# A state-space mixer in a four-layer Trainium2 kernel: y computed transposed with x stationary, D as a diagonal product, the RMS scale moved behind the output projection

### What is the reference?

```python
h = (x - mu) * rsqrt(var + 1e-06) * ln_w + ln_b
zxbcdt = h @ W_in
z = zxbcdt[..., :256]
xs = silu(zxbcdt[..., 256:512])
Bc = silu(zxbcdt[..., 512:544]); Cc = silu(zxbcdt[..., 544:576])
dt = softplus(zxbcdt[..., -4:] + dt_bias)
Bc, Cc = (_rope(Bc), _rope(Cc))
...                       # chunked scan; each of 4 heads of 64: y = (C B^T * decay) (x dt)
y = (Yd + Yo) + xh * D[None, None, :, None]
y = y * silu(z)
y = y * rsqrt(mean(y * y, -1) + 1e-06) * rms_w
return x + y @ W_out      # x here is already layer-normalised, and the caller adds x again
```

### What does the change do?

y is now computed with channels on the partitions: the 64 columns of x of a head are stationary and M (256 or 128 columns) moves, two heads filling the two halves of the output's partitions. The step dt is multiplied into M, in eight instructions with a scale for each partition, instead of into x. D is a matmul with a diagonal matrix that adds into the same PSUM bank. The gate is one multiplication on 512 columns. The gated y goes into the output projection unscaled; its squares are taken on ScalarE and summed by a matmul with a column of ones, and the RMS scale is applied to the projected rows in the residual sum. The products of the mask with the decays move from GpSimd to ScalarE. z is projected transposed. The order of the steps is new, the largest lag falls from 3 to 2, and there are 18 slots. The diff is cut to its core; the projections, the rotation and the steps of softplus keep their work, with other banks and waits, and the softplus has 16 dependent steps where it had 18.

```diff
         def pool_s_rstd(pool, b):
+            s, v = S["s_rstd"], b.n * 9
             pool.wait_ge(S["s_moments"], b.n * 2 + 2)
-            rstd_chain(pool, S["s_rstd"], b.n * 7, mv[:, 0:2, 1], rs, 2, True)
+            rstd_chain(pool, s, v, mv[:, 0:2, 1], rs, 2, True)
+            pool.tensor_scalar(rs[:, 7, 0:2], rs[:, 1, 0:2], 1.0, None, ALU.add).then_inc(s, 1)
+            pool.tensor_tensor(rs[:, 7, 2:4], mv[:, 0:2, 0], rs[:, 1, 0:2], ALU.mult).then_inc(s, 1)
 
         def dve_s_norm(dve, b):
 
-            dve.wait_ge(S["s_rstd"], b.n * 7 + 7)
+            dve.wait_ge(S["s_rstd"], b.n * 9 + 9)
             wait(dve, S["s_xT"], b.n)
-            for r, o in ((6, 0), (1, NT)):
-                for t in range(NT):
-                    dve.tensor_scalar(XN[:, (o + t) * P:(o + t + 1) * P], X[:, xtile(b, t)], mv[:, t, 0:1],
-                                      rs[:, r, t:t + 1], ALU.subtract, ALU.mult).then_inc(S["s_normed"], 1)
-            dve.wait_ge(S["s_normed"], b.n * 5 + 4)
-            dve.tensor_tensor(X[:, xcols(b)], X[:, xcols(b)], XN[:, NT * P:2 * NT * P],
-                              ALU.add).then_inc(S["s_normed"], 1)
+            for t in range(NT):
+                dve.tensor_scalar(XN[:, t * P:(t + 1) * P], X[:, xtile(b, t)], mv[:, t, 0:1],
+                                  rs[:, 6, t:t + 1], ALU.subtract, ALU.mult).then_inc(S["s_normed"], 1)
...
-        def pool_s_xd(pool, b):
-
-            pool.wait_ge(S["s_silu"], b.n * 2 + 2)
...
+        def act_s_r(act, b):
+
+            act.wait_ge(S["s_dt"], b.n * DT_STEPS + DT_STEPS)
+            wait(act, S["s_seg"], b.n * 3)
             for dst, t, cols, n in ((R0, 0, slice(0, T), T), (R1, 1, slice(T, T + P), P)):
-                settle(pool)
-                pool.tensor_tensor(dst.rearrange("p (h t) -> p h t", h=MH),
-                                   W["c_upto"][:, cols].unsqueeze(1).broadcast_to([P, MH, n]),
-                                   AD[:, b.m, t * MH:(t + 1) * MH].unsqueeze(2).broadcast_to([P, MH, n]),
-                                   ALU.mult).then_inc(S["s_r"], 1)
+                for h in range(MH):
+                    act.activation(dst[:, h * n:(h + 1) * n], W["c_upto"][:, cols], ACT.Identity,
+                                   scale=AD[:, b.m, t * MH + h:t * MH + h + 1]).then_inc(S["s_r"], 1)
...
         def dve_s_m(dve, b):
-            dve.wait_ge(S["s_l"], b.n * 3 + 3)
+
             dve.wait_ge(S["s_gm"], b.n + 1)
+            dve.wait_ge(S["s_dt"], b.n * DT_STEPS + 15)
             wait(dve, S["s_y"], b.n)
-            for dst, src, cols, n in ((M0, L0, slice(0, T), T), (M1, L1, slice(T, T + P), P)):
-                heads = lambda ap: ap.rearrange("p (h t) -> p h t", h=MH)
-                dve.tensor_tensor(heads(dst), heads(src), GM[:, b.m, cols].unsqueeze(1).broadcast_to([P, MH, n]),
-                                  ALU.mult).then_inc(S["s_m"], 1)
+            for dst, src, t, cols, n in ((M0, L0, 0, slice(0, T), T), (M1, L1, 1, slice(T, T + P), P)):
+                dve.wait_ge(S["s_l"], b.n * 3 + 2 + t)
+                for h in range(MH):
+                    dve.scalar_tensor_tensor(dst[:, h * n:(h + 1) * n], src[:, h * n:(h + 1) * n],
+                                             DTV[:, b.m, t * MH + h:t * MH + h + 1], GM[:, b.m, cols],
+                                             ALU.mult, ALU.mult).then_inc(S["s_m"], 1)
 
         def pe_s_y(pe, b):
-            pe.wait_ge(S["s_m"], b.n * 2 + 2)
-            pe.wait_ge(S["s_xd"], b.n * 4 + 2)
-            for h in range(MH):
-                pe.matmul(bank[3][:, h * MP:(h + 1) * MP], M0[:, h * T:h * T + P], XD[:, b.m, 0, h * MP:(h + 1) * MP],
-                          start=(h == 0), stop=True, skip_group_check=True)
-            for h in range(MH):
-                dst = bank[4][:, h * MP:(h + 1) * MP]
-                pe.matmul(dst, M0[:, h * T + P:(h + 1) * T], XD[:, b.m, 0, h * MP:(h + 1) * MP],
-                          start=(h == 0), stop=False, skip_group_check=True)
-                mm = pe.matmul(dst, M1[:, h * P:(h + 1) * P], XD[:, b.m, 1, h * MP:(h + 1) * MP],
-                               start=False, stop=True, skip_group_check=True)
+
+            pe.wait_ge(S["s_m"], (b.n + 1) * 2 * MH)
+            pe.wait_ge(S["s_silu_x"], b.n + 1)
+            pe.wait_ge(S["s_const"], MH + 2)
+            wait(pe, S["s_gate"], b.n)
+            for k in range(2):
+                rows = lambda i: slice(i * MP, (i + 1) * MP)
+                at = lambda t: slice(k * T + t * P, k * T + (t + 1) * P)
+                sx = lambda t, i: SX[:, b.m, t, (2 * k + i) * MP:(2 * k + i + 1) * MP]
+                for i in range(2):
+                    h = 2 * k + i
+                    pe.matmul(bank[YM_BANK][rows(i), k * T:(k + 1) * T], sx(0, i), M0[:, h * T:(h + 1) * T],
+                              start=True, stop=False, skip_group_check=True)
+                for i in range(2):
+                    h = 2 * k + i
+                    pe.matmul(bank[YM_BANK][rows(i), at(1)], sx(1, i), M1[:, h * P:(h + 1) * P],
+                              start=False, stop=False, skip_group_check=True)
+                for t in range(NT):
+                    for i in range(2):
+                        mm = pe.matmul(bank[YM_BANK][rows(i), at(t)], sx(t, i), DID[:, 2 * k + i, :],
...
         def dve_s_gate(dve, b):
 
             dve.wait_ge(S["s_y"], b.n + 1)
-            dve.wait_ge(S["s_xd"], b.n * 4 + 4)
-            wait(dve, S["s_yn"], b.n * 2)
-            for t in range(NT):
-                dve.tensor_tensor(Y3[:, t, :], bank[3 + t][:, 0:DI], SZ[:, b.m, t, DI:], ALU.add).then_inc(S["s_ysum"], 1)
-            dve.wait_ge(S["s_ysum"], b.n * 4 + 2)
-            for t in range(NT):
-                dve.tensor_tensor(Y3[:, t, :], Y3[:, t, :], SZ[:, b.m, t, 0:DI], ALU.mult).then_inc(S["s_ysum"], 1)
-            dve.wait_ge(S["s_ysum"], b.n * 4 + 4)
-            for t in range(NT):
-                dve.bn_stats(lst[:, t, :], Y3[:, t, :]).then_inc(S["s_ybn"], 1)
-            dve.wait_ge(S["s_ybn"], b.n * 2 + 2)
-            wait(dve, S["s_yr"], b.n * 4)
-            settle(dve)
-            for t in range(NT):
-                dve.bn_aggr(lmv[:, t, :], lst[:, t, :]).then_inc(S["s_ymoments"], 1)
+            dve.wait_ge(S["s_silu_z"], b.n + 1)
+            wait(dve, S["s_out"], b.n)
+            wait(dve, S["s_square"], b.n)
+            dve.tensor_tensor(YG, bank[YM_BANK][:, :], SZ[:, b.m, :], ALU.mult).then_inc(S["s_gate"], 1)
+
+        def act_s_square(act, b):
+            act.wait_ge(S["s_gate"], b.n + 1)
+            wait(act, S["s_ssq"], b.n)
+            act.activation(YQ, YG, ACT.Square).then_inc(S["s_square"], 1)
+
+        def pe_s_out(pe, b):
+
+            pe.wait_ge(S["s_gate"], b.n + 1)
+            wait(pe, S["s_resid_added"], b.n * 2)
+            pe.wait_ge(S["s_hT"], min(b.n + 2, NB) if isinstance(b.n, int) else b.n + 2)
+            for t in range(NT):
+                for k in range(2):
+                    mm = pe.matmul(bank[T_BANK][:, T + t * P:T + (t + 1) * P],
+                                   YG[:, k * T + t * P:k * T + (t + 1) * P], W["s_wout"][:, k * P:(k + 1) * P],
+                                   start=(k == 0), stop=(k == 1), skip_group_check=True)
+            mm.then_inc(S["s_out"], 1)
+            pe.wait_ge(S["s_square"], b.n + 1)
+            wait(pe, S["s_mean"], b.n)
+            for t in range(NT):
+                at = SSQ_COLS.start + t
+                for k in range(2):
+                    mm = pe.matmul(bank[T_BANK][:, at:at + 1], YQ[:, k * T + t * P:k * T + (t + 1) * P],
+                                   ones[:, 0:1], start=(k == 0), stop=(k == 1), skip_group_check=True)
+            mm.then_inc(S["s_ssq"], 1)
+
+        def dve_s_mean(dve, b):
+            dve.wait_ge(S["s_ssq"], b.n + 1)
+            wait(dve, S["s_yr"], b.n)
+            dve.tensor_scalar(yrs[:, 0, :], bank[T_BANK][:, SSQ_COLS], 1.0 / DI, 1e-6, ALU.mult,
+                              ALU.add).then_inc(S["s_mean"], 1)
...
         def pool_s_yr(pool, b):
-            s, v = S["s_yr"], b.n * 4
...
+            pool.wait_ge(S["s_mean"], b.n + 1)
+            wait(pool, S["s_resid_added"], b.n * 2)
+            settle(pool)
+            pool.tensor_tensor(yrs[:, 1, :], yrs[:, 0, :], power[:, 0:2], ALU.pow).then_inc(S["s_yr"], 1)
 
         def dve_s_resid(dve, b):
             dve.wait_ge(S["s_out"], b.n + 1)
-            dve.tensor_tensor(X[:, xcols(b)], X[:, xcols(b)], bank[5][:, 0:T], ALU.add).then_inc(S["s_resid_added"], 1)
...
-
-        MIXER_ORDER = (("seg", 2), ("yn", 3), ("stats", 0), ("bc", 1), ("dt", 1), ("silu", 1), ("y_T", 3),
-                       ("mul", 2), ("norm", 0), ("rope", 1), ("out", 3), ("dt2", 1), ("gate", 2), ("proj", 0),
-                       ("gm", 1), ("exps", 0), ("resid", 3), ("xd", 1))
+            dve.wait_ge(S["s_yr"], b.n + 1)
+            for t in range(NT):
```

(159 more changed lines are left out.)

147 lines of the change are left out of this document (59 added, 88 removed).

### What did one profiled run look like?

How to read it: one execution, slowest core, us unless ns; L and a number is a source line. 1 busy time by engine, 2 the same in 40 slices (tenths; PEclk the granted TensorE clock), 3 DMA queues, 4 the chain that set the end, 5 groups by cost and what they waited for, 6 DMA issues and landing times. The chain is left out here.

```text
span 1992.3 us, 39305 instructions
## 1 busy us (share of the span) xinstructions
PE 1734.2 (87%) x12560; PEld 1176.3 (59%) x12560; DVE 1188.6 (60%) x2841; ACT 665.4 (33%) x1330; POOL 571.7 (29%) x1075
## 2 busy tenths in 40 slices
PE   2687888899999979999979888983899999799999
PEld 1455555566666646766745655662566666467766
DVE  3555555677777724344358888872677777344442
ACT  1244444445455542122112222220255455321121
POOL 3111111232322202222145555544232322122221
PEclk9688888999999989999967787675699999799999
DMA  5433343332322300000000000001233322000000
GB/s 166 117 99 99 108 111 105 99 88 79 88 80 83 87 8 1 1 0 0 0 0 1 0 0 0 0 0 32 77 86 81 85 80 79 1 6 11 5 11 11
DMA packets 105513, 98.93 MB, mean 50 GB/s; under 512 B 41241, under 2 KB 90137, under 8 KB 105148
## 3 DMA queue, kind: packets, MB, share of 16 engines
q1 hardware_dynamic: 75820, 90.08, 16.2%
q10 hardware_dynamic: 29584, 7.47, 1.8%
HBM read 69.06 MB, written 27.26 MB: 48 GB/s over the span
## 5 line engine op out<-in xcount | busy, mean ns | idle before, releaser
L548 ACT ACTIVATE PR<-bank 128x512 f32<-128x512 f32 x576 | 341.6, 596 | 373.9 <-PE bank L650 239.0
L382 DVE TENSOR_REDUCE NM<-bank 128x2 f32<-128x512 f32 x384 | 257.7, 684 | 56.5 <-PE bank L650 55.1
L646 PE MATMUL bank<-w_c_masks,w_c_identb 128*128 128x256 bf16 x768 | 219.0, 285 | 32.4 <-DMA q_tile<-NMT 22.6
L1066 PE MATMUL bank<-w_e_w,q_tile 128*128 128x128 f32 x2048 | 245.7, 278 | 0.0
L1066 PEld LDWEIGHTS bank<-w_e_w,q_tile 128*128 128x128 f32 x2048 | 233.5, 192 | 14.5 <-issue 14.5
L1041 PE MATMUL bank<-HT,w_e_w 128*128 128x512 f32 x512 | 233.2, 604 | 0.0
L1053 ACT ACTIVATE q_tile<-bank,w_e_b 128x512 f32<-128x512 f32 x128 | 87.9, 687 | 384.6 <-PE bank L1041 384.6
L1089 POOL TENSOR_TENSOR X<-X,YE 128x512 f32 (+1 forms) x64 | 81.0, 1266 | 372.7 <-DVE YE L1078 372.7
L1078 DVE TENSOR_TENSOR YE<-bank,OH 128x512 f32<-128x512 f32 x64 | 44.3, 692 | 221.4 <-PE bank L1066 221.4
L714 PE MATMUL bank<-PR,VP 128*32 128x256 f32 (+1 forms) x3072 | 169.8, 340 | 1.4 <-ACT PR L548 1.4
L653 PE MATMUL bank<-w_c_masks,w_c_identb 128*128 128x512 bf16 x384 | 154.1, 401 | 18.3 <-DVE NM L382 18.3
(11 more groups left out here) (185 smaller groups left out, 2892.9 us busy)
## 6 DMA issues: line engine op xcount, KB each, us to landing
q_tile<-q_dram SPq DMA_DIRECT2D x96, 288.0 KB
k_tile<-k_dram SPq DMA_DIRECT2D x288, 96.0 KB
q_dram<-parts SPq DMA_DIRECT2D x144, 64.0 KB, 2.0
k_dram<-parts SPq DMA_DIRECT2D x144, 64.0 KB, 2.0
a_dram<-QKVG ACTq DMA_DIRECT2D x16, 384.0 KB, 4.9
RT<-a_dram SPq DMA_DIRECT2D x48, 128.0 KB, 2.6
w_e_w<-e_w SPq DMA_DIRECT2D x2, 1024.0 KB, 5.9
out<-X SPq DMA_DIRECT2D x8, 256.0 KB, 2.3
```

The source lines that it names most:

```text
L382: dve.tensor_reduce(NM[:, b.m, h:h + 3:2, 1], src[:, :].rearrange("p (h k) -> p h k", h=2), AX.X, ALU.max, negate=True).then_inc(S["score_ ...
L548: act.activation(PR[:, u % PR_RING, :], bank[ST_BANK[u % 2]][:, :], ACT.Exp, scale=SCALE).then_inc(S["exps_done"], 1)
L646: pe.matmul(dst[:, :].rearrange("p (h t) -> p h t", h=2)[:, :, full * P:(full + 1) * P], identb[:, :], mask[:, 0:2, :], start=True, stop=F ...
L1066: mm = pe.matmul(dst[:, t * P:(t + 1) * P], HID[e % 2][:, i, t * P:(t + 1) * P], W["e_w2"][:, c * P:(c + 1) * P], start=False, stop=(i == ...
```

### How long did it take before?

| what | value |
|---|---|
| median of the timed runs | 1989.0 us |
| the profiled execution: its time, its span | 1994.11 us, 1992.3 us |
| busy over the span: PE, DVE, ACT, POOL | 87%, 60%, 33%, 29% |
| first exponential of the mixer (L1388), last residual sum (L1481) | 1027.7 us, 1352.6 us |
| first residual sum of the mixer (L1481) | 1064.8 us |
| 1100 to 1150 us: PE, DVE, ACT, POOL busy of 50 us | 45.02, 41.04, 12.55, 27.52 us |
| the same stretch: granted TensorE clock, share of full speed | 0.74 |
| product for M (L1396), one batch: mean of its two instructions | 1222 ns (1024 columns), 685 ns (512) |
| output projection (L1474), one batch on PE | 2.08 us |
| projection for B and C (L1240) on PE, transpose (L1223) on PE | 1.71 us, 0.64 us |
| eviction of the transpose to HT (L1229), tanh of B and C (L1253) on ACT | 0.56 us, 0.59 us |

### What was expected?

VectorE was taken to set the mixer slot: 14 + 4 + 4 = 22 us, less unseen overlap, about 21.3 us, +10 us over 15 slots, some 3 us back at the ends. Predicted 1996 us, between 1968 and 2024.

### What happened to the run time?

The kernel now needs 2.0% more time.

The changed kernel took 2027.55 us, the median of three runs from 2027.0 to 2029.12, against 1989.0 us before. The ratio is 1.0196, with a 95% interval from 1.0153 to 1.0239: slower by about 39 us. The profiled execution took 2027.0 us, with a span of 2025.2 us. The profiled execution of the kernel before was slower than its timed runs, so the two spans differ by less than the medians, 32.9 us.

What follows compares the result with a forecast made beforehand.

Steps and rivals of the forecast that it cites:

- VectorE sets the slot before: Mixer before the change: VectorE, busy 42.12 of 50 us with the longer in-order list, sets the 20.65 us slot.
- VectorE's busy time falls from 17 to 14 us: Mixer slot: gate products, scalings, additions and second statistics go, less work comes; VectorE busy from 17 to about 14 us.
- The new order gives it back as waits: Mixer slot: VectorE idles some 4 us for scales, about 4 us in same-batch steps, 1 to 2 us for sum of squares.
- The sum: Mixer slot: 14 + 4 + 4 = 22 us, less some unseen overlap, about 21.3 us; 15 full slots, +10 us.
- two waits of 4 us: Mixer slot: some 4 us idle between statistics and normalisation, about 4 us more uncovered from transpose through projections to tanh.
- the third wait: End of a mixer slot: the sum of squares waits for the same slot's output projection, another 1 to 2 us.
- some overlap that I cannot see: Mixer slot: an unspecified overlap taken off the 22 us to reach about 21.3 us.
- TensorE's part of the waits: Mixer slot: same-batch transpose and projections within about 4 us uncovered; sum of squares behind the output projection, 1 to 2 us.
- One slot less gives back 3 us: Ends of the mixer: one slot less gives back some 3 us.
- The way to a faster kernel: Mixer: waits for TensorE shrink, slot comes to 19.5 us, kernel about 1970 us; chance 0.37 for faster by over 0.5%.
- both of its conditions: Mixer, TensorE: half-width tiles run side by side and the granted clock, 0.70 before, rises.
- the wait for the scales: Mixer, statistics to normalisation: about 1.1 us of VectorE work stands there, GpSimd chain two steps longer, some 4 us idle.

### Why was the prediction right and wrong?

The main cause of the loss is the new order of the steps, and not the new instructions. With every new instruction kept and only the order and the lags put back in the manner of before, the kernel took 1988.12 us, 0.9975 of the kernel before (0.9953 to 0.9997), where the changed kernel has 1.0196. In the changed kernel the steps of a batch follow one another within one slot, with nearly nothing between them on VectorE: its waits rose from 2.6 to 9.0 us in a slot, more than the 4 us of work that the change took from it (17.4 to 13.4 us). The number of batches in flight is not by itself what counts: with the statistics a slot ahead there are four again, and the kernel took 2034.62 us.

- **VectorE sets the slot before** was right as far as its waits go: 17.4 us busy and 2.6 us waiting make 20.0 of 20.8 us, and the slots did not follow TensorE's clock.
- **VectorE's busy time falls from 17 to 14 us** was right: 13.4 us. Within it, M was put too low: about 1 us more was forecast, and it was 1.9 us more, 3.8 against 1.9 us. With M made in two products again (the step dt left out) the kernel took 2016.73 us.
- **The new order gives it back as waits** was right, and each wait was near its size: 3.0 us for the scales from GpSimd (some 4 forecast), 2.5 us for the projection of dt and 1.3 us for the tanh (together 3.8, about 4 forecast), 1.65 us for the sum of squares (1 to 2 forecast). The first was put too high by a reading: of the 5.2 us between statistics and normalisation before, 0.98 us were already a wait, and one GpSimd step of that chain took 1.30 us beside the product for M, where the same step takes 0.22 us in the changed kernel.
- **The sum is where it failed.** It added 14 us of work and two waits of 4 us to 22, left out the third wait that it had just named, 1 to 2 us for the sum of squares, and then took 0.7 us off, to 21.3 us, "less some overlap that I cannot see". With the third wait and nothing taken off, its own terms give 23 to 24 us. Measured are 13.4 us of work, 9.0 us of waits (1.65 us of them that third one) and 0.5 us of short gaps, 22.95 us. Over 15 slots the 1.6 us that were missed in each make 25 us, most of the way from the 1996 us forecast to the 2027.55 us measured.
- **TensorE's part of the waits was not priced by its clock**, and this is why the slots are unequal. In a slot where the granted clock was 0.92, VectorE waited 1.3 us for the projection of dt and 0.85 us for the sum of squares, and the slot took 21.3 us; in one with 0.71 it waited 3.0 and 2.5 us, and the slot took 24.6 us. That the best slots, 21.0 us, come close to the forecast is luck: there too the third wait is paid, and it is made up by two others that were put too high. In the kernel before, the slots stayed at 20.6 to 21.2 us through the same falls of the clock.
- **One slot less gives back 3 us** was wrong. The mixer took 352.0 us before, which is 15 slots of 20.8 us and 40 us for the ends, and 384.7 us after, 15 of 22.95 us and again 40 us.
- **The way to a faster kernel** did not open, though both of its conditions came. Tiles of half the width did run side by side: four matmuls of 256 moving columns took 0.65 us with 64 stationary columns each (L1430) and 1.13 us with 128 (L1265). The mean granted clock of the mixer's middle rose from 0.73 to 0.80. But on a chain that waits this shortens only some slots to 21 us.

The forecast named the wait for the scales as the first of the waits. By itself it costs nothing that can be measured: with the statistics a slot ahead, 2034.62 us. Nor does the branch beside it: with the decay sums cut to 64 columns, 2031.72 us. With both, 1990.44 us, level with the kernel before. They are parallel branches into the same transpose, and they end close to each other: in a slot with a granted clock of 0.92 the normalisation is done 0.7 us after the decay sums, in one with 0.71 the decay sums are done 1.7 us after the normalisation.

### What carries over to other kernels?

When an in-order schedule is rewritten, count for each wait what independent work of other batches stands in front of it on that engine; a shorter busy time is worth nothing if this cover goes with it. Add up every wait that the analysis has named. The length of a wait is not its price: where two branches meet, take away each alone and both together before either is given a price. And once the slot is one dependent chain, every engine on it has to be priced, TensorE at both levels of its clock, and no overlap subtracted that the timeline doesn't show.

### What did the runs show of the hardware?

- **The clock of TensorE.** In the mixer it changes between full and half every few microseconds in all these kernels, and mean busy time does not tell which has more: a granted clock of 0.74 with 176.88 of 200 us busy before, 0.81 with 154.39 us after, 0.81 with eight matmuls more in each slot and 166.80 us, 0.66 with the short decay sums and 145.07 us. The Trainium skill, "TensorE: Matmul & The Clock Gate", section "HAM oscillation — how this bites in real kernels", tells of a kernel whose waits for data between bursts of matmuls dropped the clock to half again and again, and which was faster once its matmuls were kept together. That the clock goes up and down agrees with this trace (0.92 in one slot and 0.71 in another of the same work). The gap of 2.2 us that was filled here did not raise it (0.81 both times); whether it is one of those that drop the clock, no run shows.
- **VectorE beside GpSimd.** A product of 8 columns (L1343) took 152 ns with GpSimd idle and 1227 ns while GpSimd multiplied 512 columns, and the eight products for M took 3.76 us beside that GpSimd instruction and 2.72 us without it, in the kernel with only the order changed. The Trainium skill, "SBUF — State Buffer", section "Who interferes with whom", says that VectorE and GpSimd share a pair of ports under an exclusive lock. That agrees with the instruction of 1227 ns: in the slot looked at it ended at 1164.93 us, right behind the GpSimd instruction, which ended at 1164.90 us.
- **Tiles of half the width.** Four matmuls of 256 moving columns took 0.65 us where each has 64 stationary columns and they fill the two halves of the output's partitions in turn, and 1.13 us with 128 stationary columns, at a granted clock of 1.00 in both stretches. At half clock they took 1.12 us and, in the kernel with the short decay sums, 2.08 us.
